# One block over sixteen sequences: ScalarE's Silu table loaded two steps later, down's third part between score groups, GpSimd's differences ahead of its results

## The chip, the cores and the metric

The kernel runs on one core of a Trainium2 chip. The metric is the device time of one launch in microseconds (us), the median of several runs. A launch computes all sixteen sequences.

## What is computed

The input x is 16 sequences of 512 tokens of 128 features, fp32. Each token is normalised over its features (`xn`). Two branches use it. The first is a block with a recurrent mixer (4 heads of 64, 16 states each) and a gated feed-forward network of width 352:

```python
h = x + _mixer(_rmsnorm(x, norm1_w), in_proj_w, conv_w, conv_b, A_log, dt_bias, D, out_proj_w)
hn = _rmsnorm(h, norm2_w)
ffn = jax.nn.silu(hn @ gate_w.T) * (hn @ up_w.T) @ down_w.T
return h + ffn
```

The second is a matmul with token-wise int8 quantised inputs, followed by a Silu:

```python
xn = _layernorm(x, axis=-1)
s = _L0_attn_ref(xn, ...)
g = _silu(_L0_ffn_ref(xn, weight_q, weight_scale, bias))
x = x + s * g
```

## The kernel before, in words

Sequences are worked in eight pairs, 1,024 tokens each (`T`, eight tiles of 128 tokens, `NT`). The program is fully unrolled and written by hand: each engine has its own list of instructions, in the order in which the code stands, and engines wait for each other only by semaphores. A function `stage(k, par)` for each engine runs for k = -1 to 7. Stage k finishes pair k (mixer outputs, projection, feed-forward, result) and at the same time prepares pair n = k + 1 and starts the front of pair k + 2. Stage -1 holds the weight loads and the front of pair 0, stage 7 (`last_stage`) only pair 7.

The recurrence is computed in chunks of 128 tokens. TensorE makes score blocks (`scores`, L555, many 32-row matmuls into W1 for the first two heads and W2 for the others), VectorE masks them (`mask_scores`, L1288), TensorE multiplies them with the transposed u (`outputs_within`, L583), makes the chunk states (`state_terms`, L568), VectorE scans these (`advance_state`, L1298), and TensorE adds what the states give (`outputs_from_state`, L597). Then come skip and gate on VectorE (L1306, L1316), the output projection (L605), the addition of the mixer to h (`add_mixer`, L1322), squares of h on ScalarE (`squares`, L957), its root on GpSimd (L379), the normalised h on VectorE (L1340) and its transposition on TensorE (L649), which ScalarE copies to SBUF (`evacuate_hnT`, L961).

The feed-forward width of 352 is cut in parts of 128, 128 and 96. `gate_up` (L620) makes gate in W0 and up in W2, ScalarE makes the Silu of gate in `sg` (`gate`, L1176), VectorE multiplies to `ff` (`feed`, L1426). The third part, 96 wide, is packed: 64 rows of each sequence side by side in the two halves of the array (L627) and 32 rows of each quarter in its four strips (L630), so that Silu and product of that part work on 768 columns instead of 1,024. `down_whole` (L667) multiplies the first two parts, `down_rest` (L676, L685) the packed third. `add_down` (L1328) adds the sum to h.

At the end of a stage TensorE transposes u of the next pair into W1 and W2 (`u_to_tokens`, L537), ScalarE copies both to `uT` (`evacuate_u`, L951), and only then may scores be written into W1 and W2. A third set of work joins there: the step sizes `dt`. VectorE prepares them (`front`, L1366, L1368), ScalarE takes Exp and Ln (`softplus`, L1021, L1023), VectorE finishes them (`steps`, L1372, semaphore `dt_ready`), and ScalarE starts its chain of roots on them (`root_of_steps`, L1027).

ScalarE changes its function table three times in a stage: logarithm and exponential (L1019, in `softplus`), trigonometric (L1161), and Silu (L1178). GpSimd computes small factors, the decays' differences (L420 to L431), scaled queries and keys (L448 to L461), scale and bias of the second branch (L385, L387) and, at the end of its stage, the products and results (L479, L481). SyncE issues every DMA: the spreading of keys and queries over partitions (L278), x for the normalisation (L269) and again for the result (L284), and the output (L308).

## Time and profile before

| | us |
|---|---|
| median of 3 runs | 446.47 |
| lowest and highest of them | 446.17 and 450.24 |
| the profiled execution, whole | 448.81 |
| its span, first to last instruction | 447.0 |

The profile is of one execution, with 1.8 us outside of the span. In the order of their share of the span TensorE is busy for 91%, VectorE for 81%, ScalarE for 73%, GpSimd for 57%. Times in rows are in us from the start of the span.

### The profile page before, as it was taken

Reading aid. Unit: us, or ns where it says so; the run is one execution under the profiler, and the core shown is the slowest. Engines: PE = TensorE matmul, PEld = TensorE weight load, DVE = VectorE, ACT = ScalarE, POOL = GpSimd, SP = SyncE. Lnnn points to the kernel's source line nnn. Section 1 sums busy time; section 2 is a strip of 40 time slices with the busy share of each in tenths; the row PEclk is TensorE's granted clock in tenths of the full one; section 3 lists DMA queues with packets and bytes.
Section 4 is the critical chain, followed back from the end, with each engine's and each line's share of the span. In section 5 each row is a group of like instructions: output and inputs, shape, how many; then the busy total and the mean of one; then the engine's idle time right before and its main releaser. Section 6 shows DMA issues by size and latency. Waiting matters only on the chain.

```text
span 447.0 us, 12443 instructions
## 1 busy us (share of the span) xinstructions
PE 406.7 (91%) x5204; PEld 260.9 (58%) x5204; DVE 360.8 (81%) x507; ACT 328.3 (73%) x631; POOL 252.9 (57%) x281
## 2 busy tenths in 40 slices
PE   8625799998899989998999989997999999999887
PEld 3212577367653877447753867456763677458645
DVE  6788969888688979888988989887797789854833
ACT  2599969779787779779897779778597786856231
POOL 5272960697317881498517881498515761398250
PEclk9956969999899989999999999998899999999999
DMA  5104301402132032400332032400204021400301
GB/s 192 48 9 108 84 7 53 94 1 69 39 77 65 1 97 59 94 3 25 85 79 63 0 98 59 95 0 25 80 4 96 2 80 27 95 1 4 96 2 47
DMA packets 34136, 24.18 MB, mean 54 GB/s; under 512 B 4640, under 2 KB 29472, under 8 KB 34080
## 3 DMA queue, kind: packets, MB, share of 16 engines
q1 hardware_dynamic: 34080, 23.38, 20.2%
q8 instruction: 41, 0.67, 0.7%
q14 instruction: 15, 0.12, 0.1%
HBM read 10.00 MB, written 4.19 MB: 32 GB/s over the span
## 4 chain that ended last, share of the span: by engine, by line
PE 48%; DVE 22%; ACT 12%; issue 10%; POOL 5%; SPq 1%; DMA 1%; DVEq 0%; POOLq 0%; ACTq 0%
PE W L620 10%; PE W L583 7%; PE W L555 6%; PE W L491 4%; DVE u L1277 3%; PE W L627 3%; PE Y L605 3%; PE W L597 3%; DVE bst L1227 3%; DVE bc L1366 3%; DVE u L1306 2%; PE W L720 2%; ACT hnx L957 2%; ACT L1019 2%; DVE kk L1470 2%
## 5 line engine op out<-in xcount | busy, mean ns | idle before, releaser
L379 POOL TENSOR_TENSOR hst<-hst,mhalf 128x4 f32<-128x4 f32 x16 | 17.2, 1075 | 93.2 <-ACT hnx L957 93.2
L1277 DVE SCALAR_TENSOR_TENSOR u<-W,col,u 128x1018 f32<-128x1018 f32 (+2 forms) x48 | 61.3, 1277 | 0.9
L620 PE MATMUL W<-hnT,wgu 128*128 128x512 f32 x112 | 54.7, 610 | 0.2
L1288 DVE TENSOR_TENSOR gs<-W,row 128x1024 f32<-128x1024 f32 x32 | 38.5, 1221 | 17.8 <-PE W L555 17.5
L491 PE MATMUL W<-xrT,win 128*128 128x512 f32 x96 | 49.9, 633 | 3.1 <-DVE qm L1477 3.1
L555 PE MATMUL W<-qcb,kc 32*32 32x96 f32 (+3 forms) x2048 | 35.8, 245 | 9.4 <-ACT uT L951 6.4
L555 PEld LDWEIGHTS W<-qcb,kc 32*32 32x32 f32 x2048 | 29.9, 108 | 15.7 <-issue 14.5
L583 PE MATMUL W<-gs,uT 128*64 128x128 f32 x512 | 38.9, 300 | 0.1
L1426 DVE TENSOR_TENSOR ff<-sg,W 128x1024 f32<-128x1024 f32 (+1 forms) x21 | 23.7, 1129 | 16.3 <-PE W L620 8.6
L448 POOL TENSOR_TENSOR ke<-kc,rt 128x1024 f32<-128x1024 f32 x8 | 15.8, 1971 | 36.0 <-issue 25.8
L583 PEld LDWEIGHTS W<-gs,uT 128*64 128x64 f32 x512 | 30.8, 149 | 3.9 <-issue 1.1
L620 PEld LDWEIGHTS W<-hnT,wgu 128*128 128x128 f32 x112 | 19.0, 189 | 24.0 <-issue 13.4
L458 POOL TENSOR_TENSOR qcb<-q,rt 128x768 f32<-128x768 f32 (+2 forms) x24 | 29.1, 1240 | 0.6
L667 PEld LDWEIGHTS W<-wd,ff 128*128 128x128 f32 x224 | 26.0, 192 | 4.9 <-issue 4.9
L491 PEld LDWEIGHTS W<-xrT,win 128*128 128x128 f32 x96 | 17.1, 198 | 20.0 <-issue 14.4
L1078 ACT ACTIVATE u<-u 128x1024 f32<-128x1024 f32 x16 | 17.1, 1068 | 14.7 <-DVE u L1277 14.7
L667 PE MATMUL W<-wd,ff 128*128 128x128 f32 x224 | 27.8, 278 | 0.0
L1176 ACT ACTIVATE sg<-W 128x1024 f32<-128x1024 f32 x14 | 14.3, 1025 | 18.2 <-DVE ff L1426 18.2
L1306 DVE SCALAR_TENSOR_TENSOR u<-u,col,W 128x512 f32<-128x512 f32 x32 | 22.5, 743 | 4.8 <-PE W L597 4.4
L957 ACT ACTIVATE hnx<-xnx 128x129 f32<-128x129 f32 x64 | 19.0, 299 | 9.5 <-DVE xnx L1322 9.4
L1073 ACT ACTIVATE xnx<-xa,st 128x128 f32<-128x128 f32 x56 | 22.2, 480 | 0.0
L481 POOL TENSOR_TENSOR res<-g,xf 128x512 f32<-128x512 f32 x14 | 20.7, 1480 | 1.1
(213 smaller groups left out, 1067.5 us busy)
## 6 DMA issues: line engine op xcount, KB each, us to landing
xa<-in_x SPq DMA_DIRECT2D x8, 512.0 KB, 4.0
kc<-kk SPq DMA_DIRECT2D x32, 128.0 KB, 2.4
qf<-qq SPq DMA_DIRECT2D x32, 128.0 KB, 2.4
xf<-in_x SPq DMA_DIRECT2D x8, 512.0 KB, 5.5
out<-res SPq DMA_DIRECT2D x15, 256.0 KB, 2.9
rt<-rx SPq DMA_DIRECT2D x32, 24.0 KB, 2.1
row<-in_rows SPq DMA_DIRECT2D x1, 384.0 KB, 4.3
wgu<-in_w_gu SPq DMA_DIRECT2D x1, 352.0 KB, 3.5
```

The source lines that it names most:

```text
L458: TT(qc[:, :, i, SUB * (i + 1):].rearrange(blocks, t=SUB), q0b[:, :, i + 1:, :], later.unsqueeze(3).broadcast_to([P, NT, NSUB - 1 - i, SUB ...
L491: return mm(W[:, SEQ * b:SEQ * b + SEQ], w, xrT[:, par, b, TAPS - 1:], start=True, stop=True)
L555: last[e] = mm(W[s0:s0 + SUB, SEQ * e + P * j + s0:SEQ * e + P * j + P], kc[r, CB * b + j, s0:s0 + SUB], qc[r, CB * b + j, i, s0:], start= ...
L583: i_ = mm(W0[DH * e:DH * e + DH, SEQ * c_ + P * j:SEQ * c_ + P * j + P], uT[:, CB * b + j, DH * hh:DH * hh + DH], gs[:, hh, P * j:P * j + ...
L620: return mm(W[0:w, SEQ * b:SEQ * b + SEQ], wgu[:, which, P * f:P * f + w], hnT[:, SEQ * b:SEQ * b + SEQ], start=True, stop=True)
L667: mm(W0[:, P * j:P * j + P], ff[:, f, P * j:P * j + P], wd[:, f, :], start=first, stop=first, skip_group_check=True)
L957: A(hnx[:, j, :], xnx[:, k % 3, j, :], ACT.Square, accum_out=hst[:, 0, j:j + 1]).then_inc(h_sq, 1)
L1073: A(xn_of(m)[:, j, :], xa[:, j, :], ACT.Identity, bias=st[:, 6, j:j + 1], scale=st[:, 1, j:j + 1]).then_inc(xn_ready, 1)
L1277: V.scalar_tensor_tensor(uv, W[:].rearrange("p (b t) -> p b t", b=BP)[:, :, 0:SEQ - sh], c(C_CW + TAPS * c_ + i), uv, ALU.mult, ALU.add).t ...
L1288: V.tensor_tensor(gs[:, 2 * c_:2 * c_ + 2, :].rearrange("p e (c t) -> p (e c) t", t=P), chunks((W1, W2)[c_][:]), mask2, ALU.mult).then_inc ...
L1306: V.scalar_tensor_tensor(u[:, par, c_, tt], u[:, par, c_, tt], c(C_D + c_), W0[:, SEQ * c_:SEQ * c_ + SEQ], ALU.mult, ALU.add).then_inc(sk ...
L1426: V.tensor_tensor(ff[:, f, 0:cols_], sg[:, 0:cols_], W2[:, 0:cols_], ALU.mult).then_inc(ff_ready, 1)
```

## The change

Six things differ:

- ScalarE loads the Silu table after both `squares` and the first `evacuate_hnT`, instead of between the two `squares`. At the end of the stage it makes Silu of u's second half after `place_own_queries` and `front_tap`, copies the first half of uT, loads the logarithm table, copies the second half and then does `softplus`; before, the table and `softplus` stood ahead of both copies.
- The third part of the feed-forward is no longer packed. It is 96 rows over 1,024 columns on TensorE, ScalarE and VectorE, with 2 matmuls for each of gate and up instead of 6, and 8 in `down_rest` instead of 16.
- `down_rest` stands at the end of TensorE's stage, between the first and the second group of scores of the next pair, instead of ahead of `u_to_tokens`. `sum_squares` moves behind `outputs_within` of the second heads.
- VectorE does `front` ahead of `token_maxima`, then rounds the quantised values, masks the first scores, does `steps`, and only then `add_down`.
- GpSimd does the products of pair k - 1 (`gate_sums`) and its results (`results`) in stage k, behind the differences; before, both stood at the end of stage k - 1 ahead of them. SyncE sends the output of pair k - 1 and loads `xf` of pair k behind the keys and queries of stage k; before, at the border of the stages.
- Stage 0 has an order of its own: the scores and products on TensorE go ahead of the wait for `dt_ready`, VectorE masks two groups before `steps` and quantises pair 1 later, and ScalarE copies the keys ahead of `own_decays`.

The core of the diff:

```diff
@@ -279,9 +276,6 @@
                 n = k + 1
-                if has_cur(k):
-                    reused(sp_, res_ready, 2 * k)
-                    sp_.dma_start(xf[:], tokens(x_t, k)).then_inc(xf_in, SEM_DMA)
                 if has_next(k):
@@ -293,19 +287,23 @@
                     lanes(qf, qq, lambda a, phase: a[:, phase].rearrange("p (c t) -> p c t", t=P), qf_in)
-                    if not has_cur(k):
-                        load_x(k + 3)
-                if has_cur(k):
+                if not has_cur(k):
+                    load_x(k + 3)
+                    return
+                if not has_next(k):
+                    sp_.wait_ge(yg_ready, 4 * k + 2)
+                if not isinstance(k, int) or k > 0:
                     for b in range(BP):
-                        if not has_next(k) and b:
-                            for i in range(2):
-                                sp_.wait_ge(res_ready, 2 * k + 2 + i)
-                                c0 = CB + i * CB // 2
-                                sp_.dma_start(tokens(out_t, k, c0, CB // 2), res[:, c0:c0 + CB // 2]).then_inc(out_done, SEM_DMA)
-                            continue
-                        sp_.wait_ge(res_ready, 2 * k + b + 1)
-                        sp_.dma_start(tokens(out_t, k, CB * b, CB), res[:, CB * b:CB * b + CB]).then_inc(out_done, SEM_DMA)
+                        sp_.wait_ge(res_ready, 2 * k - 1 + b)
+                        sp_.dma_start(tokens(out_t, k - 1, CB * b, CB), res[:, CB * b:CB * b + CB]).then_inc(out_done, SEM_DMA)
+                sp_.dma_start(xf[:], tokens(x_t, k)).then_inc(xf_in, SEM_DMA)
+                if not has_next(k):
+                    for i, (first, n_) in enumerate(((0, CB), (CB, CB // 2), (CB + CB // 2, CB // 2))):
+                        sp_.wait_ge(res_ready, 2 * k + 1 + i)
+                        sp_.dma_start(tokens(out_t, k, first, n_), res[:, first:first + n_]).then_inc(out_done, SEM_DMA)
             stages(stage)
@@ -386,6 +384,23 @@
                 TT(gk[:], gk[:], row[:, R_BIAS, :].unsqueeze(1).broadcast_to([P, NT, P]), ALU.add).then_inc(g_bias, 1)
+            def gate_sums(k):
+                pool.wait_ge(g_ready, k + 1)
+                for b in range(BP):
+                    cc = slice(CB * b, CB * b + CB)
+                    pool.wait_ge(s_ready, 2 * k + b + 1)
+                    TT(g[:, cc], g[:, cc], xn_of(k)[:, cc], ALU.mult).then_inc(sg_done, 1)
+            def results(k):
+                pool.wait_ge(xf_in, SEM_DMA * (k + 1))
+                reused(pool, out_done, SEM_DMA * BP * k)
+                for b in range(BP):
+                    cc = slice(CB * b, CB * b + CB)
+                    pool.wait_ge(sg_done, 2 * k + b + 1)
+                    TT(res[:, cc], g[:, cc], xf[:, cc], ALU.add).then_inc(res_ready, 1)
             def last_stage(k):
@@ -430,8 +445,13 @@
                     nc.gpsimd.tensor_scalar(rx[:, :, MID:OWN], rx[:, :, MID:OWN], 0.0, None, ALU.min).then_inc(block_diff, 1)
-                    if has_norm(k):
-                        rms_factors(k + 2)
+                if not isinstance(k, int) or k > 0:
+                    gate_sums(k - 1)
+                if has_norm(k):
+                    rms_factors(k + 2)
+                if not isinstance(k, int) or k > 0:
+                    results(k - 1)
                 if not has_next(k):
@@ -463,22 +483,12 @@
                         scale_and_bias(n)
-                    pool.wait_ge(g_ready, k + 1)
-                    pool.wait_ge(xf_in, SEM_DMA * (k + 1))
-                    reused(pool, out_done, SEM_DMA * BP * k)
-                    for b in range(BP):
-                        cc = slice(CB * b, CB * b + CB)
-                        pool.wait_ge(s_ready, 2 * k + b + 1)
-                        TT(g[:, cc], g[:, cc], xn_of(k)[:, cc], ALU.mult).then_inc(sg_done, 1)
-                        pool.wait_ge(sg_done, 2 * k + b + 1)
-                        TT(res[:, cc], g[:, cc], xf[:, cc], ALU.add).then_inc(res_ready, 1)
             stages(stage)
@@ -620,22 +630,8 @@
                           start=True, stop=True)
-            def gate_up_rest(W, which):
-                for b in range(BP):
-                    mm(W[64 * b:64 * b + 64, 0:SEQ], wgu[:, which, 2 * P:2 * P + 64], hnT[:, SEQ * b:SEQ * b + SEQ],
-                       start=True, stop=True)
-                for q in range(4):
-                    i_ = mm(W[32 * q:32 * q + 32, SEQ:REST], wgu[:, which, 2 * P + 64:NF], hnT[:, SEQ // 2 * q:SEQ // 2 * q + SEQ // 2],
-                            start=True, stop=True)
-                i_.then_inc(gu_mm, 1)
             def gate_up(k, W, which, f):
-                if f == 2:
-                    gate_up_rest(W, which)
-                    return
                 for b in range(BP):
@@ -669,24 +665,11 @@
             def down_rest(k):
-                for i in range(CB):
-                    for b in range(BP):
-                        r, j = slice(64 * b, 64 * b + 64), CB * b + i
-                        mm(W0[:, P * j:P * j + P], ff[r, 2, P * i:P * i + P], wd[r, 3, :], start=False, stop=True,
-                           skip_group_check=True)
-                for i in range(CB):
-                    if i == CB // 2:
-                        pe.wait_ge(rest_mm, k + 1)
-                    for b in range(BP):
-                        r, j = slice(32 * (2 * b + i // 2), 32 * (2 * b + i // 2) + 32), CB * b + i
-                        t0 = SEQ + P * (i % 2)
-                        i_ = mm(W0[:, P * j:P * j + P], ff[r, 2, t0:t0 + P], wd[r, 4, :], start=False, stop=True,
-                                skip_group_check=True)
-                    if i == CB // 2 - 1:
-                        i_.then_inc(rest_mm, 1)
-                i_.then_inc(down_mm, 2)
+                for j in range(NT):
+                    i_ = mm(W0[:, P * j:P * j + P], ff[0:FT[2], 2, P * j:P * j + P], wd[0:FT[2], 2, :], start=False, stop=True,
+                            skip_group_check=True)
+                    if j % CB == CB - 1:
+                        i_.then_inc(down_mm, 1)
             def last_stage(k, par):
@@ -836,16 +819,26 @@
                 pe.wait_ge(keT_ready, 2 * k + 1)
-                sum_squares(n)
-                pe.wait_ge(dt_ready, n + 1)
-                state_terms(k, 0)
                 if k == 0:
+                    sum_squares(n)
                     pe.wait_ge(sz_ready, 3)
-                reused(pe, s_ready, 2 * k)
-                outputs_within(k, 0, 0)
-                scores(k, 1, 0)
-                outputs_within(k, 0, 1)
-                scores(k, 1, 1)
+                    pe.wait_ge(uT_ready, 2)
+                    outputs_within(0, 0, 0)
+                    scores(0, 1, 0)
+                    outputs_within(0, 0, 1)
+                    pe.wait_ge(dt_ready, 2)
+                    state_terms(0, 0)
+                    scores(0, 1, 1)
+                else:
+                    pe.wait_ge(dt_ready, n + 1)
+                    state_terms(k, 0)
+                    pe.wait_ge(s_ready, 2 * k)
+                    outputs_within(k, 0, 0)
+                    scores(k, 1, 0)
+                    outputs_within(k, 0, 1)
+                    sum_squares(n)
+                    scores(k, 1, 1)
                 outputs_from_state(k, 0)
@@ -910,8 +903,6 @@
                 down_whole(k, 1)
-                pe.wait_ge(ff_ready, 3 * k + 3)
-                down_rest(k)
                 pe.wait_ge(u_ready, 2 * n + 2)
@@ -926,6 +917,9 @@
                 scores(n, 0, 0)
+                pe.wait_ge(ff_ready, 3 * k + 3)
+                down_rest(k)
             stages(stage)
@@ -1155,8 +1150,13 @@
                 norms_of_bc(n)
-                own_decays(n)
-                evacuate_keys(k, 1)
+                if k == 0:
+                    evacuate_keys(0, 1)
+                    own_decays(1)
+                else:
+                    own_decays(n)
+                    evacuate_keys(k, 1)
                 block_decays(n)
@@ -1170,14 +1170,11 @@
                     reused(act, ff_ready, 3 * k + f)
-                    if f == 2:
-                        A(sg[:, 0:REST], W0[:, 0:REST], ACT.Silu).then_inc(gsilu, 1)
-                    else:
-                        A(sg[0:w, :], W0[0:w, :], ACT.Silu).then_inc(gsilu, 1)
-                act.preload_act_table_set("silu_and_others")
+                    A(sg[0:w, :], W0[0:w, :], ACT.Silu).then_inc(gsilu, 1)
                 squares(k, 1)
                 evacuate_hnT(k, W0[:, 0:SEQ], 0)
+                act.preload_act_table_set("silu_and_others")
                 silu_z(n, W2)
@@ -1193,14 +1190,15 @@
                     front_tokens(k + 2, par, (X, Y))
-                    silu_u(n, nxt, 1)
                     place_own_queries(n)
                     front_tap(k + 2)
+                    silu_u(n, nxt, 1)
                     silu_g(k)
                     silu_bc(k + 2)
+                    evacuate_u(n, 0, W1)
+                    act.preload_act_table_set("natural_log_exp_and_others")
+                    evacuate_u(n, 1, W2)
                     softplus(k + 2)
-                    evacuate_u(n, 0, W1)
-                    evacuate_u(n, 1, W2)
                 else:
@@ -1422,8 +1420,7 @@
                     dve.wait_ge(gsilu, 3 * k + f + 1)
-                    cols_ = REST if f == 2 else T
-                    V.tensor_tensor(ff[:, f, 0:cols_], sg[:, 0:cols_], W2[:, 0:cols_], ALU.mult).then_inc(ff_ready, 1)
+                    V.tensor_tensor(ff[0:w, f, :], sg[0:w, :], W2[0:w, :], ALU.mult).then_inc(ff_ready, 1)
                 def sum_decays():
@@ -1508,18 +1505,23 @@
                     token_stats(2)
-                    quantise(1)
                     mask_scores(0, 0, 0)
-                    steps(1)
-                    round_quantised(1)
                     return
...
                 mask_scores(k, 0, 1)
-                advance_state(k, 0)
-                sum_decays()
-                mask_scores(k, 1, 0)
+                if k == 0:
+                    steps(1)
+                    mask_scores(0, 1, 0)
+                    advance_state(0, 0)
+                    sum_decays()
+                    quantise(1)
+                    round_quantised(1)
+                else:
+                    advance_state(k, 0)
+                    sum_decays()
+                    mask_scores(k, 1, 0)
                 half_angles()
@@ -1550,17 +1552,16 @@
                 if has_norm(k):
+                    front(k + 2)
                     token_maxima(k + 2)
-                if has_norm(k):
-                    front(k + 2)
                     token_scales(k + 2)
                     quantise(k + 2)
+                    round_quantised(k + 2)
+                mask_scores(n, 0, 0)
+                if has_norm(k):
+                    steps(k + 2)
                 add_down(k, 0)
                 add_down(k, 1)
-                if has_norm(k):
-                    steps(k + 2)
-                    round_quantised(k + 2)
-                mask_scores(n, 0, 0)
             stages(stage)
```

The first place is on TensorE, from the last part of the feed-forward of pair k to the scores of pair k + 1, in stage 0 (`wd,ff` is down, `row,u` the transposition of u, `row,ke` that of keys, `qcb,kc` scores). Before:

```order
L676 MATMUL W<-wd,ff 128x128 x8
L685 MATMUL W<-wd,ff 128x128 x8
L537 MATMUL W<-row,u 128x128 x16
L542 MATMUL Y<-row,ke 128x128 x3
L555 MATMUL W<-qcb,kc 32x128 x2
```

And after the change:

```order
L663 MATMUL W<-wd,ff 128x128 x8
L547 MATMUL W<-row,u 128x128 x16
L552 MATMUL Y<-row,ke 128x128 x3
L565 MATMUL W<-qcb,kc 32x128 x2
...
L565 MATMUL W<-qcb,kc 32x32 x2
L669 MATMUL W<-wd,ff 128x128 x8
L565 MATMUL W<-qcb,kc 32x128 x2
```

L663 is `down_whole` after the change and L669 `down_rest`: 8 matmuls now stand for 16, and behind 16 pairs of score rows instead of ahead of the transpositions.

The second place is on ScalarE, around the squares of h in stage 0 (`hnx,hst` are the squares with their sums, `hnT` the transposed h, `sz` the Silu of z). Before:

```order
L957 ACTIVATE hnx,hst<-xnx 128x129 x4
L1178 ACT_TABLE_LOAD
L957 ACTIVATE hnx,hst<-xnx 128x129 x4
L961 ACTIVATE hnT<-W 128x512
L1083 ACTIVATE sz<-W 128x1024
L999 ACTIVATE u<-W,col 128x1024
L961 ACTIVATE hnT<-W 128x512
```

And after the change:

```order
L951 ACTIVATE hnx,hst<-xnx 128x129 x8
L955 ACTIVATE hnT<-W 128x512
L1177 ACT_TABLE_LOAD
L1076 ACTIVATE sz<-W 128x1024
L993 ACTIVATE u<-W,col 128x1024
L955 ACTIVATE hnT<-W 128x512
```

The load moved behind four more squares and one copy, and stays ahead of the Silu of z and of the second copy of the transposed h.

The third place is on VectorE at the end of stage 0, from the statistics of a later pair to the masks of pair 1 (`bc` and `dt` are `front` and `steps`, `hnx` and `xq` the quantising, `xnx<-W` is `add_down`, `gs` the masked scores). Before:

```order
L1248 TENSOR_REDUCE st<-xnx 128x8
L1366 SCALAR_TENSOR_TENSOR bc<-Y,col,bc 128x256 x3
L1368 TENSOR_SCALAR dt<-X,col 128x512
L1252 TENSOR_SCALAR xscl<-st 128x8
L1254 RECIPROCAL st<-xscl 128x8
L1261 TENSOR_TENSOR hnx<-xnx,st 128x8x128
L1328 TENSOR_TENSOR xnx<-W,xnx 128x4x128 x2
L1372 SCALAR_TENSOR_TENSOR dt<-X,col,dt 128x512
L1267 TENSOR_SCALAR xq<-hnx 128x1024
L1288 TENSOR_TENSOR gs<-W,row 128x1024 x2
```

And after the change:

```order
L1364 SCALAR_TENSOR_TENSOR bc<-Y,col,bc 128x256 x3
L1366 TENSOR_SCALAR dt<-X,col 128x512
L1246 TENSOR_REDUCE st<-xnx 128x8
L1250 TENSOR_SCALAR xscl<-st 128x8
L1252 RECIPROCAL st<-xscl 128x8
L1259 TENSOR_TENSOR hnx<-xnx,st 128x8x128
L1265 TENSOR_SCALAR xq<-hnx 128x1024
L1286 TENSOR_TENSOR gs<-W,row 128x1024
L1370 SCALAR_TENSOR_TENSOR dt<-X,col,dt 128x512
L1326 TENSOR_TENSOR xnx<-W,xnx 128x4x128 x2
L1286 TENSOR_TENSOR gs<-W,row 128x1024
```

`front` moved ahead of the maxima, and the rounding and one mask moved ahead of `steps` and `add_down`.

## Rows read from the trace of the kernel before

**Rows 1.** page, section 1: busy us, share of the span, instructions

```profile
PE 406.7 (91%) x5204; PEld 260.9 (58%) x5204; DVE 360.8 (81%) x507; ACT 328.3 (73%) x631; POOL 252.9 (57%) x281
```

**Rows 2.** chain that ended last: start us, us, what; one gate and up group

```profile
80.85 2.67 PE W L620 x6
...
184.58 2.67 PE W L620 x6
...
234.13 2.67 PE W L620 x6
...
386.59 2.67 PE W L620 x6
```

**Rows 3.** timeline, PE: start us, us, line, tiles [idle before <-releaser]; a stop in stage 5

```profile
311.89 0.26 PE L555 MATMUL W<-qcb,kc 32*32 32x32 f32 x2 [1.77 <-issue]
```

**Rows 4.** windows: us, busy of five engines, PEclk, DMA share, GB/s

```profile
56.00:58.00 2.00, 2.00 (x68) 1.54 (x68) 0.98 (x1) 1.90 (x5) 1.92 (x2) 0.50 0.03 8
...
116.00:118.00 2.00, 2.00 (x12) 1.08 (x12) 1.78 (x3) 1.66 (x4) 0.41 (x1) 0.50 0.06 12
312.00:314.00 2.00, 2.00 (x28) 1.15 (x27) 1.22 (x1) 1.26 (x3) 0.17 (x1) 0.50 0.46 117
```

**Rows 5.** timeline, ACT, stage 3 around the Silu table and the third part

```profile
228.90 1.28 ACT L1178 ACT_TABLE_LOAD   x1
230.19 0.31 ACT L957 ACTIVATE hnx<-xnx 128x129 f32<-128x129 f32 x1
...
234.17 0.60 ACT L961 ACTIVATE hnT<-W 128x512 f32<-128x512 f32 x1
...
244.12 0.81 ACT L1174 ACTIVATE sg<-W 128x768 f32<-128x768 f32 x1
```

**Rows 6.** timeline, PE, stage 3 and both its borders

```profile
208.60 1.90 PE L555 MATMUL W<-qcb,kc 32*32 32x128 f32 x128 [1.08 <-ACT uT L951]
...
216.23 0.92 PE L597 MATMUL W<-q,sbd 32*64 32x128 f32 x24
...
240.60 1.88 PE L620 MATMUL W<-hnT,wgu 128*128 128x512 f32 x4
242.41 1.08 PE L627 MATMUL W<-hnT,wgu 128*64 128x512 f32 x4
243.42 0.64 PE L630 MATMUL W<-hnT,wgu 128*32 128x256 f32 x8
...
246.82 1.95 PE L667 MATMUL W<-wd,ff 128*128 128x128 f32 x16
...
252.27 1.16 PE L676 MATMUL W<-wd,ff 64*128 64x128 f32 x16
253.36 1.50 PE L685 MATMUL W<-wd,ff 32*128 32x128 f32 x16
```

**Rows 7.** timeline, DVE, stage 3: mixer added to h, third product, steps

```profile
229.11 0.69 DVE L1322 TENSOR_TENSOR xnx<-W,xnx 128x512 f32<-128x512 f32 x1 [0.35 <-PE W L605]
...
246.03 0.95 DVE L1426 TENSOR_TENSOR ff<-sg,W 128x768 f32<-128x768 f32 x1 [1.10 <-PE W L630]
...
257.13 0.75 DVE L1372 SCALAR_TENSOR_TENSOR dt<-X,col,dt 128x512 f32<-128x512 f32 x1
```

**Rows 8.** timeline, PE, start of stage 0

```profile
53.72 0.54 PE L568 MATMUL X<-uT,keT 128*32 128x64 f32 x24 [1.90 <-DVE dt L1372]
```

**Rows 9.** timeline, DVE, stage 0: first chunk states of the second sequence

```profile
67.21 0.56 DVE L1298 TENSOR_TENSOR_SCAN sbd<-rho,X 128x192 f32<-128x192 f32 x1 [1.36 <-PE X L568]
```

**Rows 10.** timeline, PE, from stage 6 to the last one

```profile
407.34 1.90 PE L555 MATMUL W<-qcb,kc 32*32 32x128 f32 x128
...
410.04 2.13 PE L583 MATMUL W<-gs,uT 128*64 128x128 f32 x32
```

**Rows 11.** timeline, ACT, at the same place

```profile
406.17 1.94 ACT L951 ACTIVATE uT<-W 128x1024 f32<-128x1024 f32 x2
```

**Rows 12.** DMA issues, 300 to 320 us: count, KB each, us to landing

```profile
xf<-in_x SPq DMA_DIRECT2D x1, 512.0 KB, 5.4
```

14 lines of the change are left out of this document (6 added, 8 removed).

## The prediction

> **What bounds the kernel now.** I read the shares first: TensorE is busy for 91% of the span and no other engine is near it [rows 1]. Then the chain of waits, for the length of a stage: the same gate and up group starts at 80.85 in stage 0 and at 386.59 in stage 6, six stages in 305.74 us, so 50.96 us each, but stage 2 to 3 takes 49.55 (234.13 - 184.58) [rows 2]. Then TensorE's timeline in that undisturbed stage. It has one wait worth the name: 1.08 us ahead of the scores, for ScalarE's copy of uT [rows 6]. The reader is to see that the stage is a ring of short hand-overs with TensorE nearly always at work, so that a delay of another engine counts only where TensorE then has nothing to do.
>
> The slower stages are a second matter. In stage 5 TensorE stops for 1.77 us in the middle of the scores, with no semaphore to blame [rows 3], and behind it the granted clock is 0.50, which is 1.2 GHz, though TensorE is busy for all of that time [rows 4]. The same half clock shows in stage 1 at 116 to 118 and in stage 0 at 56 to 58 [rows 4], there after a wait of 1.90 us for `dt` [rows 8]. An undisturbed stage would be about 49.1 (stage 2 to 3 less some 0.45 of such stops, my reading of its timeline). So 305.74 - 6 x 49.1 = 11.1 us of stops and half clock lie in the six stages.
>
> **Stage 0's own order.** Today TensorE has the first scores done and waits 1.90 for `dt` [rows 8]. In the new order `dt` is asked for only after two products and one more group of scores, which have their inputs. VectorE masks at once instead of quantising first (1.2 to 1.5). By a walk with the durations of the rows, the second sequence's chunk states, scanned at 67.21 now [rows 9], come at 63.0, and at 64.2 if the next gap, about 1.5 us ahead of its products, brings a stretch at 1.2 GHz in its turn. I take -3.5 us; both ends are -2 (only the wait goes) and -4.5.
>
> **The Silu table.** Now the load starts at 228.90 and the squares of the second half follow at 230.19 [rows 5]. Their input is ready at 229.11 + 0.69 = 229.80 [rows 7]. So of the 1.28 us of the load 0.9 lies in a gap of ScalarE and 0.39 on the path. Behind the first copy of hnT there is no gap: the whole 1.28 pushes the Silu of z, the tap of u and the second copy of hnT, which starts at 234.17 now [rows 5]. The first copy itself waits for TensorE's transpositions and hardly gets earlier. TensorE's up matmuls need W2 free (Silu of z) and its second half needs that hnT: it gets two new gaps of about 0.8 us and is 1.16 us late behind them, and another 0.25 for the next Silu. This speaks against the change. The bounds: 0 if something else holds TensorE there anyway, 1.4 if all of it counts. The row also bears on a rule: the squares start 0.01 us behind the load's end, so the load costs its 1.28 us and nothing around it [rows 5]. The Trainium skill (ScalarE: Activation LUTs, "What ACT_TABLE_LOAD costs") puts 1.38 us of drain on each change of table besides the 1.283 of the load. The trace agrees with the load and not with the drain.
>
> **The unpacked third part.** Two half-width matmuls took 1.01 (242.41 to 243.42) and the four strips 0.6, some 1.6 us; a full pair, four records, takes 1.8 from start to start (240.60 to 242.41), or 1.7 without the change of shape behind it [rows 6]. That is +0.15 for gate and the same for up. VectorE's product took 0.95 for 768 columns [rows 7] and grows by 256 columns, +0.26; the Silu of 0.81 [rows 5] grows by +0.2. `down_rest` took from 252.27 to 254.8, 2.5 us; eight full matmuls take 1.9 (246.82's sixteen records are eight matmuls) [rows 6], so -0.6. TensorE's work falls by 0.3 us in a stage, but what grows lies ahead of the convolution and of `front`, so VectorE arrives there 1.85 us later than now (1.34 from the table and the hand-overs, 0.26 product, the rest TensorE's).
>
> **The border of the stages.** With `down_rest` out of the way, TensorE would transpose u at once, and ScalarE copies the first half ahead of the table, so the wait of 1.08 [rows 6] goes: the first scores start some 1.9 us earlier than now against a shift of 1.6 carried in. But `softplus` now stands behind a copy, the table and the second copy, and `steps` behind quantising, rounding and a mask. `dt`, finished at 257.13 now [rows 7], comes at about 259.6, and the sum of down is asked for directly behind. So TensorE meets two small waits there, 0.2 for `dt` and 0.75 for `add_down`, and makes `down_rest` in between. Its first product from the states, at 216.23 now [rows 6], so 265.78 one stage on, comes at 265.95. The walk ends with keys copied 0.65 later and the next output projection, and with it the next mixer sum, 0.55 later. A stage without stops is then 49.55 + 0.5 = 50.05 against 49.1. Bounds: 48.9 (table free) to 50.5.
>
> **GpSimd, SyncE.** The differences start as soon as VectorE's sum is there; they waited for it already, so no gain. The moved products and results (5.5 us) fall into 9 us in which GpSimd waits for the squares of h, and cost 0; without that cover they would cost the squares' root at most 0.6. `xf` (512 KB, 5.4 us to land [rows 12]) and the outputs move from the scores, TensorE's densest instructions, to the gate and up matmuls. If they feed the stops [rows 3], these shrink.
>
> **Into the last stage.** There TensorE has no front work. It is late by 1.6, ScalarE's copies (406.17 now [rows 11]) follow two scalings and come 1.8 late, TensorE waits nearly 2 us for them, and then `down_rest`, 1.9 us, stands between the scores and the products, which need the whole sum of down: these start at 413.4 instead of 410.04 [rows 10]. +3.3 us, bounds 1.5 and 5 (a half-clock stretch behind the gap).
>
> **The sum.** From the profiled execution: 448.81 - 3.5 (stage 0) - 305.74 + 6 x 50.05 (= 300.3) + 3.3 = 443.2 without any stop or half clock. I keep half of the 11.1 us of now, 5.5: outputs and `xf` are elsewhere and a `down_rest` spreads the scores, but new gaps of TensorE come in. 448.7 us. The execution profiled is 2.3 above the median of 446.47; as the sum takes out what made it slow (its stops) before it adds a share, I count the result as that of a median run. That is +0.5%, no difference that a measurement of this kernel can tell (about 1%).
>
> The Trainium skill (Runtime: NRT & Kernel Launch, "Instruction fetch mechanics") says that the fetch of instructions hides behind the pace of issue. The stop of 1.77 us with no semaphore is no proof of a fetch, but nothing else that the trace shows explains it. If it is one, the trace doesn't agree; if the rule holds, the move of the outputs is worth nothing and the 5.5 us stay nearer to 11.
>
> **Rivals.**
> - *The table's new place costs nothing* (rows for: ScalarE has free time, 73%; against: the copy of hnT starts behind work without a gap). Then 448.7 - 6 x 1.1 = 442, and with the stops gone 437 to 438. Faster, from a saving of 1.1 us in a stage on.
> - *The clock falls in the new gaps.* Two gaps of 0.8 us within 2.5 us, in each stage, are about as much as the one of 1.77 or 1.90 behind which the clock was 0.50. A stretch at half clock costs half its length; the three seen are 2 us and more [rows 4], 3 to 4 us with what is around them, so 1.7 each. In half of seven stages this gives 448.7 + 6 = 455, in all 460. It decides from two such stretches on. Against: the 1.08 wait of each stage mostly brought no fall.
> - *A drain with each load* would be another 1.38 laid on the path in each of seven stages: 448.7 + 9.7 = 458. The row speaks against it.
> - *The border gains nothing, and `dt` is the next wait*: if `dt` comes another 1 us later, 6 us more, 454. For it: three pieces of work were put ahead of it on two engines.
>
> **Chances.** Forecast, within 1% (442.0 to 450.9): 0.43. Faster, table free or all stops gone together with a better stage 0: 0.22. Slower: clock in the gaps 0.20, `dt` 0.12, drain 0.03, together 0.35. The range of 440 to 457 leaves out the ends of both.
>
> **What would show it.** Right: hnT's second copy about 1.2 us later behind the same mixer sum; TensorE's gaps of 0.8 ahead of the second half of gate; scores without a wait for uT; 50.0 us in an undisturbed stage; products of the last stage late by 3. Wrong: an undisturbed stage below 49.3 or above 51; half clock at the same place of each stage; stage 0 not shorter by 2 us or more.

## The result, and the profile after

| | before | after |
|---|---|---|
| median of 3 runs, us | 446.47 | 462.95 |
| lowest and highest | 446.17 and 450.24 | 461.59 and 463.58 |
| profiled execution, its span | 448.81, 447.0 | 463.58, 461.8 |

The ratio is 1.034 with a 95% interval of 1.0245 to 1.0429: slower by about 15 us. The forecast was 448.7, and its range ended at 457. Executions of one kernel fall into a fast and a slow state; medians here are of all runs of a kernel, ratios of the fast ones alone.

The page of after, sections 1 and 4 (busy shares; then the chain that ended last, by engine). The second row of section 4 has no partner in [rows 1]: before, the same shares were PE 48%, DVE 22%, ACT 12%.

```profile
PE 408.2 (88%) x4980; PEld 264.1 (57%) x4980; DVE 369.6 (80%) x507; ACT 331.1 (72%) x631; POOL 262.0 (57%) x281
...
PE 46%; DVE 29%; ACT 12%; issue 9%; POOL 2%; DMA 1%; DVEq 0%; ACTq 0%; POOLq 0%
```

TensorE has nearly the busy time of before (406.7) in a longer span, so it waits more. VectorE and GpSimd are the engines that grew: 8.8 and 9.1 us more busy time with the same numbers of instructions. VectorE also has 7 points more of the chain. The wider third product explains some 1.8 of its 8.8. The rest is instructions that the change didn't touch.

The chain of after, the same gate group of stages 2 and 3, as in [rows 2]:

```profile
187.87 1.98 PE W L630 x4
...
239.46 1.98 PE W L630 x4
```

Stage 2 to 3 takes 51.59 where it took 49.55. The others take the same 51.6, but for 51.9 from stage 5 to 6: there is not one stop of TensorE on `issue` left in them, where before there were six, 4.9 us together, such as that of [rows 3]. So every stage lost 2.5 us against the 49.1 of an undisturbed one, and the vanished stops, with the half clock behind them, gave 11 back over six stages (6 x 2.5 = 15, of which 4.2 are left).

The timeline of before in stage 3, VectorE's two rows that the next paragraph reads:

```profile
219.03 1.29 DVE L1316 TENSOR_TENSOR u<-u,sz 128x512 f32<-128x512 f32 x2
...
223.61 0.69 DVE L1453 TENSOR_TENSOR th<-th,rk 128x513 f32<-128x513 f32 x1
```

The timeline of after in stage 3, GpSimd and VectorE first, then ScalarE and TensorE:

```profile
219.80 2.77 POOL L393 TENSOR_TENSOR g<-g,xnx 128x512 f32<-128x512 f32 x2
220.78 2.34 DVE L1314 TENSOR_TENSOR u<-u,sz 128x512 f32<-128x512 f32 x2
...
226.01 2.96 POOL L402 TENSOR_TENSOR res<-g,xf 128x512 f32<-128x512 f32 x2
226.15 1.67 DVE L1450 TENSOR_TENSOR th<-th,rk 128x513 f32<-128x513 f32 x1
...
229.06 1.28 DVE L1314 TENSOR_TENSOR u<-u,sz 128x512 f32<-128x512 f32 x2
230.39 2.05 PE L615 MATMUL W<-wo,u 128*128 128x128 f32 x16 [1.26 <-DVE u L1314]
...
234.90 0.60 ACT L955 ACTIVATE hnT<-W 128x512 f32<-128x512 f32 x1 [0.41 <-PE W L645]
235.51 1.28 ACT L1177 ACT_TABLE_LOAD   x1
236.81 1.02 ACT L1076 ACTIVATE sz<-W 128x1024 f32<-128x1024 f32 x1
237.88 1.12 PE L630 MATMUL W<-hnT,wgu 128*128 128x512 f32 x2 [0.36 <-ACT sz L1076]
238.81 0.60 ACT L955 ACTIVATE hnT<-W 128x512 f32<-128x512 f32 x1
239.46 1.98 PE L630 MATMUL W<-hnT,wgu 128*128 128x512 f32 x4 [0.46 <-ACT hnT L955]
```

Two places can be seen. The two multiplications of u by `sz` take 2.34 at 220.78, beside GpSimd's products, and 1.28 at 229.06, where GpSimd rests: same line, same shape. The addition on `th` (the angles) takes 1.67 beside GpSimd's results, where it took 0.69. These slowed pairs of rows stand in stages 1 to 6, the slowed additions in stages 1 to 5. Behind both, TensorE waits 1.26 for u ahead of the second output projection. Then the table: 1.28 between the copies of hnT, and TensorE with its two gaps, 0.36 and 0.46. The second mixer sum starts at 232.48 and the second copy of hnT 6.33 later; before these were 229.11 and 234.17, 5.06 apart [rows 5, 7].

The timeline of after, TensorE, at the border into stage 3 and then from stage 6 into the last stage, as in [rows 6] and [rows 10]:

```profile
207.91 1.06 PE L565 MATMUL W<-qcb,kc 32*32 32x128 f32 x64 [0.40 <-ACT uT L945]
208.90 2.05 PE L669 MATMUL W<-wd,ff 96*128 96x128 f32 x16
...
212.28 0.54 PE L578 MATMUL X<-uT,keT 128*32 128x64 f32 x24 [0.33 <-DVE dt L1370]
213.32 1.09 PE L593 MATMUL W<-gs,uT 128*64 128x128 f32 x16 [0.50 <-DVE xnx L1326]
...
416.26 1.06 PE L565 MATMUL W<-qcb,kc 32*32 32x128 f32 x64 [1.34 <-ACT uT L945]
417.25 3.54 PE L669 MATMUL W<-wd,ff 96*128 96x128 f32 x16
420.72 1.92 PE L565 MATMUL W<-qcb,kc 32*32 32x128 f32 x64
...
423.36 3.68 PE L593 MATMUL W<-gs,uT 128*64 128x128 f32 x32
```

The border is as it was walked: the wait for uT falls from 1.08 to 0.40, and small ones for `dt` (0.33) and for the sum of down (0.50) come. At the end, `down_rest` takes 3.54 where it takes 2.05 at 208.90. The windows of after say why (us, busy time of five engines, TensorE's clock, DMA share, GB/s):

```profile
419.00:421.00 2.00, 2.00 (x31) 1.78 (x35) 0.87 (x2) 0.00 (x0) 1.17 (x2) 0.50 0.00 0
```

TensorE's granted clock is 0.50 (1.2 GHz) from about 417 to 427, behind the gaps of 0.72 (ahead of the transpositions of u, at 412.24) and of 1.34. These gaps alone don't bring it: a_tiny, below, has the same two and runs there at full clock.

Cut at the start of stage 0's and stage 6's second output projection and at the last stage's first product, the 14.8 us between the two profiled executions lie so: up to stage 0's projection +1.9 (73.7, now 75.6), the six stages from there +4.2 (305.7, now 309.9), from there to the first product +7.2 (30.6, now 37.9), and the last stage +1.5.

### The profile page after: what moved, and what is told of

The parts are those of the page before. It is cut to its first block, busy times and chain, and to the rows that moved or that the text cites. A ratio compares the mean times of both kernels' runs of the same rounds, so it can differ in the third digit from the quotient of the medians.

```text
span 461.8 us, 11997 instructions
## 1 busy us (share of the span) xinstructions
PE 408.2 (88%) x4980; PEld 264.1 (57%) x4980; DVE 369.6 (80%) x507; ACT 331.1 (72%) x631; POOL 262.0 (57%) x281
## 4 chain that ended last, share of the span: by engine, by line
PE 46%; DVE 29%; ACT 12%; issue 9%; POOL 2%; DMA 1%; DVEq 0%; ACTq 0%; POOLq 0%
PE W L630 14%; PE W L501 6%; PE W L593 5%; PE W L565 4%; PE W L615 4%; DVE gs L1286 3%; DVE u L1304 3%; DVE u L1314 3%; DVE bst L1225 2%; DVE th L1450 2%; ACT u L993 2%; DVE u L1275 2%; PE W L703 2%; ACT L1177 2%; ACT hnT L955 2%
## 5 line engine op out<-in xcount | busy, mean ns | idle before, releaser
L630 PE MATMUL W<-hnT,wgu 128*128 128x512 f32 (+1 forms) x168 | 82.0, 610 | 6.4 <-ACT hnT L955 3.2
L630 PEld LDWEIGHTS W<-hnT,wgu 128*128 128x128 f32 (+1 forms) x168 | 27.5, 180 | 44.0 <-issue 24.4
L377 POOL TENSOR_TENSOR hst<-hst,mhalf 128x4 f32<-128x4 f32 x16 | 19.5, 1218 | 56.4 <-ACT hnx L951 56.4
L1423 DVE TENSOR_TENSOR ff<-sg,W 128x1024 f32<-128x1024 f32 (+1 forms) x21 | 25.6, 1217 | 22.4 <-PE W L630 22.4
L593 PE MATMUL W<-gs,uT 128*64 128x128 f32 x512 | 37.5, 294 | 5.7 <-DVE xnx L1326 3.0
L565 PE MATMUL W<-qcb,kc 32*32 32x128 f32 (+3 forms) x2048 | 34.7, 238 | 3.3 <-ACT uT L945 3.3
L435 POOL TENSOR_TENSOR ekq<-big 128x512 f32<-128x512 f32 x8 | 9.4, 1174 | 49.1 <-DVE big L1428 49.0
L1173 ACT ACTIVATE sg<-W 128x1024 f32<-128x1024 f32 (+1 forms) x21 | 21.5, 1023 | 18.9 <-DVE ff L1423 17.1
L663 PEld LDWEIGHTS W<-wd,ff 128*128 128x128 f32 x224 | 26.0, 192 | 4.9 <-issue 4.9
L663 PE MATMUL W<-wd,ff 128*128 128x128 f32 x224 | 27.8, 278 | 0.0
L1314 DVE TENSOR_TENSOR u<-u,sz 128x512 f32<-128x512 f32 x32 | 26.9, 880 | 0.0
L615 PE MATMUL W<-wo,u 128*128 128x128 f32 x128 | 16.9, 287 | 8.3 <-DVE u L1314 8.3
```

The lines of the kernel that those rows point to most:

```text
L565: last[e] = mm(W[s0:s0 + SUB, SEQ * e + P * j + s0:SEQ * e + P * j + P], kc[r, CB * b + j, s0:s0 + SUB], qc[r, CB * b + j, i, s0:], start= ...
L593: i_ = mm(W0[DH * e:DH * e + DH, SEQ * c_ + P * j:SEQ * c_ + P * j + P], uT[:, CB * b + j, DH * hh:DH * hh + DH], gs[:, hh, P * j:P * j + ...
L615: i_ = mm(W[:, P * j:P * j + P], u[:, par, c_, SEQ * b + P * j:SEQ * b + P * j + P], wo[:, c_, :], start=(c_ == 0), stop=(c_ == 1))
L630: return mm(W[0:w, SEQ * b:SEQ * b + SEQ], wgu[:, which, P * f:P * f + w], hnT[:, SEQ * b:SEQ * b + SEQ], start=True, stop=True)
L663: mm(W0[:, P * j:P * j + P], ff[:, f, P * j:P * j + P], wd[:, f, :], start=first, stop=first, skip_group_check=True)
L1314: V.tensor_tensor(u[:, par, c_, tt], u[:, par, c_, tt], sz[:, c_, tt], ALU.mult).then_inc(yg_ready, 1)
```

## The experiments

"Stage" is the time between the second output projections of two neighbouring stages without a stop, from the timeline; for the b_ kernels, whose stages differ, it is the shortest. The kernels of a block share their runs of the kernel before, whose median was 446.86, 450.51, 448.15 and 448.3 in the four blocks. Names beginning with a_ start from the changed kernel, with b_ from the kernel before; a_tiny and c_best_tiny leave out most of the outputs.

| kernel | median, us | ratio to before, 95% | stage, us |
|---|---|---|---|
| after | 462.95 | 1.0245 to 1.0429 | 51.60 |
| a_tiny | 452.44 | 1.0044 to 1.0138 | 50.28 |
| a_pool_back | 469.25 | 1.0326 to 1.0616 | 53.1 to 54.0 |
| a_table_back | 452.61 | 1.0039 to 1.0143 | 50.33 |
| a_pack | 460.1 | 1.0175 to 1.0345 | 51.16 |
| b_sp_late | 444.35 | 0.9834 to 0.9972 | 49.1 |
| b_table_late | 457.13 | 1.0092 to 1.0315 | 50.31 |
| b_unpack | 457.72 | 1.012 to 1.0322 | 50.15 |
| b_pool_sp_late | 457.17 | 1.0137 to 1.0315 | 51.6 |
| a_last_back | 459.76 | 1.0223 to 1.0372 | 51.59 |
| a_table_pack | 449.51 | 0.9992 to 1.0097 | 49.90 |
| a_best | 446.99 | 1.0003 to 1.0082 | 49.91 |
| b_sp_stage0 | 445.71 | 0.99 to 1.0005 | 49.1 |
| c_best_tiny | 438.4 | 0.9755 to 0.9892 | 48.60 |
| c_res_behind | 450.91 | 1.0054 to 1.0171 | 50.72 |
| b_sp_late_again | 441.9 | 0.9773 to 0.9974 | 49.1 |

**First block: the changed kernel with one suspect taken away.** a_tiny keeps GpSimd's instructions in place and makes them small:

```diff
-                    TT(g[:, cc], g[:, cc], xn_of(k)[:, cc], ALU.mult).then_inc(sg_done, 1)
+                    cc = slice(CB * b, CB * b + 1)
+                    TT(g[:, cc, 0:8], g[:, cc, 0:8], xn_of(k)[:, cc, 0:8], ALU.mult).then_inc(sg_done, 1)
...
-                    TT(res[:, cc], g[:, cc], xf[:, cc], ALU.add).then_inc(res_ready, 1)
+                    TT(res[:, cc, 0:8], g[:, cc, 0:8], xf[:, cc, 0:8], ALU.add).then_inc(res_ready, 1)
```

> The changed kernel with GpSimd's products and results of pairs 0 to 6 cut to 8 columns of one token tile each (the rest of those outputs is left out; the output DMAs stay). Theory S (VectorE's skip, gate and angle operations are slowed by GpSimd working beside them, 2.34 us instead of 1.29 and 1.67 instead of 0.69 in a stage, and this delays the sum of the mixer): a stage from 51.6 to about 50.1, the kernel from 463 to about 453. Rival T (the loss of a stage is the Silu table and the late dt, GpSimd only happens to be there): within 2 us of 463.

The timeline of a_tiny at the same place of stage 3, and at the last hand-over:

```profile
218.12 1.29 DVE L1316 TENSOR_TENSOR u<-u,sz 128x512 f32<-128x512 f32 x2
...
223.12 0.69 DVE L1452 TENSOR_TENSOR th<-th,rk 128x513 f32<-128x513 f32 x1
...
226.43 2.05 PE L617 MATMUL W<-wo,u 128*128 128x128 f32 x16
...
407.21 2.05 PE L671 MATMUL W<-wd,ff 96*128 96x128 f32 x16
```

Both rows of VectorE are at 1.29 and 0.69 again and TensorE's wait of 1.26 is gone: 1.32 us in a stage and 10.5 us of the median. VectorE's busy time falls from 369.6 to 357.9. TensorE's other waits in a stage stay as they were, to 0.01 us (0.19, 0.37, 0.45, 0.40, 0.33, 0.50 and 0.15 in after). Nor does VectorE wait for a result of GpSimd's there: in after its rows from 218.32 to the u that TensorE waits for follow each other without idle time. So GpSimd's moved work, though it sits in GpSimd's free time, is paid by VectorE. Two limits: `down_rest` of stage 6 is back at 2.05 in the profiled execution, so a part of the 10.5 is half clock that didn't come in this kernel; and the kernel before wasn't run with the same work left out, so the 1.32 is the price of that work at its new place, not the difference between two places.

a_pool_back puts products and results back to the end of GpSimd's stage, the rest of the change kept:

```diff
-                if not isinstance(k, int) or k > 0:
-                    gate_sums(k - 1)
                 if has_norm(k):
                     rms_factors(k + 2)
-                if not isinstance(k, int) or k > 0:
-                    results(k - 1)
...
+                    gate_sums(k)
+                    results(k)
```

> The changed kernel with GpSimd's products and results back at the end of its stage, ahead of the differences; SyncE stays late. Theory S: the gate operation is back at 1.29 us, worth 1.5 us in a stage, but the differences wait for add_down, the products and the results (some 5 us from 213.3), so they start 2 us later than 216.06 and ScalarE's exponentials with them; together 0 to 6 us faster. Rival T: the wait of the differences counts alone, 6 to 12 us slower.

It is slower still. The timeline of a_pool_back at the start of stage 3:

```profile
213.99 2.33 POOL L393 TENSOR_TENSOR g<-g,xnx 128x512 f32<-128x512 f32 x2 [3.31 <-DVE xnx L1324]
...
219.67 1.52 POOL L435 TENSOR_TENSOR ekq<-big 128x512 f32<-128x512 f32 x1
...
223.74 0.62 PE L766 MATMUL Y<-identb,xq 128*128 128x128 bf16 x8 [2.31 <-ACT keT L939]
```

In the changed border the sum of down comes late, the products wait 3.31 for it, and the differences stand behind them and the results: 219.67 where after has 216.06. TensorE then waits 2.31 for the keys. VectorE's pair by `sz` is back at 1.32 and its addition at 0.69, and the stage is longer all the same. So in the new border the old place of this work costs more than the sharing at the new one.

a_table_back and a_pack undo the table's place and the unpacking:

```diff
+                act.preload_act_table_set("silu_and_others")
                 squares(k, 1)
                 evacuate_hnT(k, W0[:, 0:SEQ], 0)
-                act.preload_act_table_set("silu_and_others")
```

> The changed kernel with the Silu table loaded between the two squares again. My step of 1.16 us in a stage: 7 stages, 7 to 8 us faster (455). Rival (TensorE has other work there and what is late is dt and the mixer's sum): under 2 us.

The timeline of a_table_back, ScalarE:

```profile
230.45 0.60 ACT L955 ACTIVATE hnT<-W 128x512 f32<-128x512 f32 x1
...
233.11 0.60 ACT L955 ACTIVATE hnT<-W 128x512 f32<-128x512 f32 x1
```

The two copies of hnT are 2.66 apart instead of 3.91: 1.27 us in a stage, all of the load. The median falls by 10.3, more than 7 x 1.27 = 8.9: from stage 6 to 7 this kernel takes 52.42 where after takes 55.07, a gain of 2.65. The half clock is not what went: `down_rest` of stage 6 still takes 3.66, and the granted clock is 0.50 from about 406 to 417.

a_pack restores `gate_up_rest`, the packed `down_rest` and the 768 columns:

```diff
+                if f == 2:
+                    gate_up_rest(W, which)
+                    return
```

> The changed kernel with the packed third part (6 matmuls for gate and for up, 16 for down_rest, 768 columns). Theory: 0.3 us of TensorE less ahead of the convolution, 0.26 less on VectorE, but 0.6 more in down_rest, which stands between the scores where TensorE waits for dt anyway: 1 to 4 us faster. Rival: down_rest's 0.6 is on the path, 0 to 3 us slower.

0.44 in a stage, 2.9 in the median. Its interval overlaps that of after, so the median alone shows no gain; the length of the stage does.

**Second block: the kernel before with one part of the change.** b_sp_late has only SyncE's new order (outputs of pair k - 1 and `xf` of pair k behind the keys and queries, as in the diff above).

> The kernel before with only SyncE's new order: outputs of pair k - 1 and the loading of xf for pair k behind the keys and queries of stage k. Theory D (the output and xf transfers slow TensorE's instruction supply among the scores): the stops without a semaphore (4.9 us in the trace of before) and the half clock behind them go, stages of 49.1 to 49.6 throughout, 7 to 10 us faster than before (437 to 440). Rival (the stops hang on where TensorE's dense instructions stand, and down_rest between the score groups removed them in the changed kernel): stops as before, within 3 us of 446.5.

The chain of b_sp_late, one gate group of stages 5 and 6:

```profile
328.39 2.67 PE W L621 x6
...
377.49 2.67 PE W L621 x6
```

49.10, the undisturbed stage. It isn't 49.1 to 49.6 throughout, as was expected: the six stages take 49.4, 50.2, 50.4, 49.8, 49.1 and 49.1. TensorE's stops on `issue` are two with 1.6 us here, against six with 4.9. This single part makes the kernel faster, by about 1%. The other traces don't bear out that it works through the stops, or that the transfers cause them. With the old order of transfers the stops sum to 4.9 (before), 2.3 (b_table_late) and 3.8 (b_unpack); with the late order to 1.6, 2.6 (the same kernel again), 0.7 (b_sp_stage0) and 3.7 (b_pool_sp_late). The two groups overlap. The longest stop of b_pool_sp_late came with nothing else under way: from 311.5 to 315.3 its queues moved one packet of 16 KB, on the queue of instructions. Its timeline:

```profile
315.32 0.26 PE L568 MATMUL W<-qcb,kc 32*32 32x32 f32 x2 [1.72 <-issue]
```

What does part the traces is the border: ten kernels start from the changed one, counting after itself, and their stops sum to 0 in seven and to 0.2 to 0.5 in three. The rival of this run's expectation, that the stops hang on where TensorE's dense instructions stand, fits that better. No run moved `down_rest` alone, so it isn't shown. Where the 1% of b_sp_late comes from stays open.

b_table_late has only the table's new place, the reverse of the diff above.

> The kernel before with only the Silu table moved behind both squares and the first copy of hnT. If its price is the same in both surroundings, 1.26 us in each of seven stages (what the changed kernel gave back when it was undone): 8 to 10 us slower, 455 to 457. Rival (the price came only together with the late dt of the changed kernel): under 4 us.

+1.2 in a stage, as in the changed kernel. The table's price in a stage doesn't depend on the rest.

b_unpack has only the unpacked third part, in the old border.

> The kernel before with only the third part unpacked. Packing it in the changed kernel gave 0.44 us in a stage. Here down_rest stands ahead of the transposition of u, on TensorE's path, and eight matmuls for sixteen save 0.6 there, against 0.3 on TensorE and 0.26 on VectorE ahead: between 2 us faster and 1 us slower. Rival (only the product's and Silu's length counts): 3 us slower.

A miss: +1.0 in its shortest stage. Its profile is of the longest of its four runs (462.91), so 1.0 is a rough figure; the wait below is 2.28 to 2.33 in each of its six borders. Its timeline at one:

```profile
373.73 1.90 PE L555 MATMUL W<-qcb,kc 32*32 32x128 f32 x128 [2.28 <-ACT uT L935]
```

The 0.6 us that `down_rest` saves turns into waiting, and more: TensorE waits 2.28 for uT instead of 1.08 [rows 6]. The rows suggest why, and no run parts it: VectorE's convolution stands behind the longer product, and ScalarE waits 2.24 for it where before it waited 1.85.

b_pool_sp_late has GpSimd's order (in the old border) and SyncE's:

```diff
-                    if has_norm(k):
-                        rms_factors(k + 2)
+                if not isinstance(k, int) or k > 0:
+                    gate_sums(k - 1)
+                if has_norm(k):
+                    rms_factors(k + 2)
+                if not isinstance(k, int) or k > 0:
+                    results(k - 1)
```

> The kernel before with GpSimd's products and results behind its differences one stage later, and SyncE's order with it. Theory S: VectorE's gate and angle operations are slowed as in the changed kernel, 1.2 to 1.5 us in a stage; against b_sp_late 8 to 10 us slower. Rival (in this kernel the differences start earlier by the work moved, and that pays for it): within 2 us of b_sp_late.

Its timeline in stage 6:

```profile
375.53 2.34 POOL L396 TENSOR_TENSOR g<-g,xnx 128x512 f32<-128x512 f32 x2
376.88 3.22 DVE L1329 TENSOR_TENSOR u<-u,sz 128x512 f32<-128x512 f32 x2
377.82 3.40 POOL L405 TENSOR_TENSOR res<-g,xf 128x512 f32<-128x512 f32 x2
380.25 2.02 PE L618 MATMUL Y<-wo,u 128*128 128x128 f32 x16 [1.30 <-DVE u L1329]
```

Here one pair of multiplications meets products and results both: 3.22 instead of 1.29. In stages 1 to 4 the pair takes 2.0 to 2.1 and the addition on `th` 1.64; in stage 5 both are at full speed, but a scan ahead of them takes 2.30 instead of 1.22, and the one after it 1.31 instead of 0.43. GpSimd's order is the only edit against b_sp_late, and the median is 13 us higher: 2.5 in an undisturbed stage, and 2.1 more of stops, which is within their spread.

**Third block: the last hand-over, stage 0, and two parts together.** a_last_back puts `down_rest` of stage 6 back ahead of `u_to_tokens`:

```diff
                 down_whole(k, 1)
+                if not has_norm(k):
+                    pe.wait_ge(ff_ready, 3 * k + 3)
+                    down_rest(k)
```

> The changed kernel with down_rest ahead of the transposition of u in stage 6 alone. From stage 6 to the last one the changed kernel lost 5.8 us up to the first product and 7.4 with it. Theory (down_rest between the score groups stands on the path there, and its gap brings the half clock over scores, down_rest and products): down_rest runs in TensorE's wait for uT, 5 to 7 us faster, 456 to 458, no half clock around 420. Rival (ScalarE's late copy of uT is the cause): 0 to 2 us faster.

3.2 us, less than expected, and within the overlap of the two intervals; from stage 6 to 7 the profiled execution gains 3.8. a_table_pack is a_table_back and a_pack together, a_best is that with a_last_back.

> The changed kernel with the Silu table back and the third part packed. If both prices are independent (10.3 and 2.9 us): 450, a stage of 49.9. If they share one chain (the third part only counts where ScalarE is late by the table): 452.

> All three undone: Silu table, packed third, down_rest of stage 6. What is left of the change is the border, GpSimd's and SyncE's order and stage 0. Sum of the prices: 444 to 445, as fast as the kernel before, with a stage of 49.9 that has no stops. Rival: not under 448, as the last hand-over's loss is ScalarE's.

a_table_pack: -13.4 where the two apart gave 10.3 and 2.9, so they add up. a_best came 2 to 3 us above its expectation, and its ratio of 1.0042 is that of a_table_pack, 1.0044. Its first product of the last stage comes at 409.38 and that of a_table_pack at 409.07, so without half clock the place of `down_rest` is worth nothing there. What a_last_back had gained was half clock: there the scores of that place take 1.90 for all 128 records, in after 1.06 and 1.92 for two halves. Which kernel gets the stretch isn't explained: after, a_table_back and a_pack have it (10 us each), a_tiny and a_table_pack do not, and all five wait 1.34 for uT ahead of it.

b_sp_stage0 is b_sp_late with stage 0's own order on all three engines.

> The kernel before with SyncE's late order and stage 0's new order. Against b_sp_late (444.4) my walk gave 3.5 us for stage 0; the trace of the changed kernel showed VectorE's rounding and half angles slowed there (1.44 and 1.55 us instead of 0.7 each) and the products of the second sequence waiting 2.6 us for the skip. Theory S (that work of VectorE beside GpSimd's differences takes it back): within 1.5 us of b_sp_late. Rival (it was the longer half clock at the start of that execution): 3 us faster.

The timelines of b_sp_late (old order in stage 0):

```profile
56.01 0.68 DVE L1268 TENSOR_SCALAR xq<-hnx 128x1024 bf16<-128x1024 f32 x1
...
59.49 1.06 POOL L421 TENSOR_TENSOR ekq<-big 128x512 f32<-128x512 f32 x1 [3.43 <-DVE big L1432]
60.45 0.74 DVE L1437 SCALAR_TENSOR_TENSOR sr<-dt,omega,sr 128x512 f32<-128x512 f32 x1
...
65.82 0.55 DVE L1299 TENSOR_TENSOR_SCAN sbd<-rho,X 128x192 f32<-128x192 f32 x1 [0.98 <-PE X L569]
```

and of b_sp_stage0 (new order):

```profile
60.17 1.96 POOL L421 TENSOR_TENSOR ekq<-big 128x512 f32<-128x512 f32 x1 [4.55 <-DVE big L1447]
61.24 1.44 DVE L1283 TENSOR_SCALAR xq<-hnx 128x1024 bf16<-128x1024 f32 x1
62.60 1.54 DVE L1452 SCALAR_TENSOR_TENSOR sr<-dt,omega,sr 128x512 f32<-128x512 f32 x1
...
65.99 1.97 PE L584 MATMUL W<-gs,uT 128*64 128x128 f32 x16 [2.60 <-DVE u L1322]
68.83 0.55 DVE L1314 TENSOR_TENSOR_SCAN sbd<-rho,X 128x192 f32<-128x192 f32 x1 [1.03 <-PE X L569]
```

The rounding to `xq` that stood ahead of GpSimd's differences now falls beside them: 1.44 instead of 0.68, and the step behind it 1.54 instead of 0.74, GpSimd's own 1.96 instead of 1.06. That is 1.6 us of slowed rows on VectorE. More comes from the quantising's multiplication (hnx, 1.20): in b_sp_late it stands at 51.14, where VectorE had nothing else to do, and in b_sp_stage0 VectorE idles for 1.73 there and multiplies at 60.01, ahead of the masks and of u. The second sequence's chunk states come 3 us later instead of 3 earlier, and the second output projection at 75.65 instead of 72.34. Over all traces the new order has it at 73.0 to 75.7 and the old one at 70.7 to 73.7, leaving out b_unpack with 77.7. The median of 445.71 against 444.35, from two blocks, can't tell this.

**Fourth block: what is left.**

> The changed kernel with the table between the squares, the third part packed and the last stage's down_rest ahead of u, as in a_best, and GpSimd's products and results of pairs 0 to 6 cut to 8 columns (these outputs are left out). It asks whether the new border gains anything when everything that cost is gone, and whether the costs add up. If they add: an undisturbed stage of 49.9 - 1.3 = 48.6, below the 49.1 of the kernel before, and about 9 us less than a_best, 437 to 438. If VectorE's slow rows were hidden once the table is back: a stage of 49.9 and 446 to 447.

48.60 in a stage (271.29 to 319.89), as the sum said. So the new border by itself is worth at most 0.5 us against 49.1: c_best_tiny leaves out the products and results of GpSimd, and the 49.1 has them. With most of the outputs left out, 438.4 is no time of a kernel that could be used.

c_res_behind is a_best with one move:

```diff
-                if not isinstance(k, int) or k > 0:
-                    results(k - 1)
                 if not has_next(k):
+                    results(k - 1)
                     last_stage(k)
...
                         factors_of_h(k, b)
+                if not isinstance(k, int) or k > 0:
+                    results(k - 1)
```

> a_best with only GpSimd's results (g + xf) moved behind the root of h's squares, where it then waits 3.7 us for the keys; the products stay. Nothing is left out. Theory (it matters beside which VectorE work GpSimd runs): the add of th goes back from 1.67 to 0.69, the product with sz stays at 2.34; of the 1.3 us in a stage some 0.3 to 0.98 come back, 2 to 7 us, so 440 to 445 where a_best has 447. Rival: VectorE's hnx, qq or the next convolution are slowed there instead, or ke comes late: 447 or more.

Its timeline, stage 3:

```profile
222.46 0.69 DVE L1486 TENSOR_TENSOR th<-th,rk 128x513 f32<-128x513 f32 x1
...
231.38 2.94 POOL L403 TENSOR_TENSOR res<-g,xf 128x512 f32<-128x512 f32 x2
231.44 1.75 DVE L1373 TENSOR_TENSOR hnx<-xnx,hst 128x512 f32<-128x512 f32 x1 [0.90 <-POOL hst L378]
233.12 2.29 DVE L1516 TENSOR_TENSOR qq<-trig,qm 128x1024 f32<-128x1024 f32 x1
233.25 0.66 PE L660 MATMUL W<-row,hnx 128*128 128x128 f32 x4 [1.25 <-DVE hnx L1373]
```

The rival came true. `th` is back at 0.69, and now the normalised h takes 1.75 instead of 0.69 and `qq` 2.29 instead of 1.22. TensorE waits 1.25 for that h, and the stage is 0.8 longer. GpSimd's time was free at both places; what differs is which of VectorE's rows run beside it.

> The kernel before with only SyncE's late order once more, now beside the two others on one chip: 0.99 of the kernel before, as in its first run (444.35 against 450.5). If the new border with GpSimd placed better beats it, the next change starts from there; if not, this is the best order found.

It came in at 441.9, 0.9874 of the kernel before. Both intervals of this kernel lie below 1, and with all outputs computed no kernel of this study has a lower median. Its stops are five with 2.6 us.

## Why the prediction was wrong

**The step that failed** is "the moved products and results (5.5 us) fall into 9 us in which GpSimd waits for the squares of h, and cost 0". Its cover was looked for on GpSimd's own queue and the price was on VectorE's: 1.3 us in each stage (a_tiny), where the median fell by 10.5 with the half clock that went too; 2.5 in a stage and 13 in all in the old border (b_pool_sp_late). The rows to see it were in the trace of before: there the differences, queries and results ran beside VectorE too, and `xr<-xnx,st` took 1.93 on average where it takes 1.45 in after. Before, these slowed rows lay off TensorE's path; the change put them on it. The Trainium skill (SBUF — State Buffer, "Who interferes with whom") says that a VectorE instruction with two SBUF inputs contends with a GpSimd instruction that reads SBUF, and one with a single input outside its fast modes doesn't. The rows agree: u by `sz`, `th`, `sr`, `qq` and hnx were slowed, and the masking of TensorE's scores, with one input from its accumulators, stayed at 1.22. That rule spoke against this change and wasn't weighed.

It isn't the only step that failed. Against the terms of the sum the profiled execution is longer by 5.4 up to stage 0's second projection, by 4.1 over the six stages (stops included), by 3.9 from there to the last stage's first product, and by 1.5 behind it.

**Stage 0, -3.5.** Wrong in sign: +1.9. The walk took the quantising for work that could be put off. Its multiplication of 1.20 had run where VectorE idled, and TensorE waited for `dt` soon after [rows 8]; put off, it delays the masks and u, and another 1.6 us are rows slowed beside GpSimd's differences (b_sp_stage0). TensorE then waits 2.60 for u. That split is read from rows; no run took the sharing away in stage 0.

**The table, +1.16 in a stage.** Right, with its mechanism: the second copy is 1.27 later behind the same sum, and taking it back gave 1.27. The gaps forecast at 0.8 each are 0.36 and 0.46. In all it cost 10.3, 2.2 more than seven steps of 1.16; the excess lies in the hand-over into the last stage. The load starts 0.01 us behind the copy ahead of it and what follows starts 0.02 us behind the load, so nothing speaks for the drain here either.

**The third part.** The terms stand each; together they cost 0.44 in the changed border. In the old border they cost about 1.0, which my list of terms didn't have: there the wait for uT grows (2.28 instead of 1.08).

**The border.** The walk held: wait for uT 0.40, for `dt` 0.33 (forecast 0.2), for the sum 0.50 (forecast 0.75), first product from the states early. The border is worth -0.5 at most (c_best_tiny). Taken apart, the undisturbed stage is 49.1 + 1.27 + 1.3 + 0.44 - 0.5 = 51.6, which is what it measured; forecast 50.05. Without GpSimd's 1.3 that sum is 50.3, so the missing term is GpSimd's.

**Stops, half of 11.1 left.** They went altogether in after. The reason given, that outputs and `xf` feed them, isn't borne out: 3.7 us of stops came in b_pool_sp_late with the late transfers, and none or at most 0.5 in any kernel with the new border. Here the sum was 5.5 too high, and it is luck that this error hid a part of the others. The guess that a stop is a fetch of instructions has rows for it: all 29 stops in the traces have a 16 KB transfer on the instruction queue 2.3 to 3 us ahead of TensorE's restart. If they are fetches, these aren't hidden.

**The last stage, +3.3.** The mechanism was right, the size wrong: the first product comes 7.2 later behind stage 6's projection. Of that 2.4 is TensorE at 1.2 GHz (1.5 in `down_rest`, 0.9 in the scores), and another 1.5 follows in the products themselves (3.68 for 2.13). Without it the delay would be 4.8 for the forecast 3.3, so the size of the plain delay was off too. My upper bound of 5 had one such stretch in it, but not on top of VectorE's lateness and the table's.

**The rivals.** The clock did not fall in the gaps of each stage, `dt` was no large wait, and no drain was seen. The time came out beyond all of them, since none of them let one engine slow another.

## What to carry to other kernels

Idle time of GpSimd is not free time. Before work is moved on it, list what VectorE does in that window, and price each VectorE instruction that reads two tensors from SBUF at two to two and a half times its time if TensorE waits behind it (1.67 for 0.69 here, 3.22 for 1.29 at worst). Before an instruction is put off, look whether it was free where it stood. And when a bundle of changes is slow, try its parts one by one: here the part meant as an accompaniment, the later outputs and `xf`, was the only one with a gain clear of the noise.

## What the runs showed of the hardware

- VectorE and GpSimd beside each other lose on both sides. Two multiplications 1.29 to 2.34 (after) and 3.22 (b_pool_sp_late), an addition 0.69 to 1.67, `qq` 1.22 to 2.29; GpSimd's difference 1.06 to 1.96 (stage 0), its two products 2.33 to 2.77. The masks of scores, with one input from TensorE's accumulators, kept their 1.22.
- Two kinds of row with a single input were slowed as well: `xq` (128x1024 to bf16) 0.68 to 1.44 in stage 0, and `rk` (128x513) 0.43 to 1.31 in b_pool_sp_late. At full speed they take 0.7 and 0.8 ns for a column, where `qq` and `th` take 1.2 and 1.3.
- TensorE's stops without a semaphore, among and just behind its 32-row scores, come with the queue of instructions: 29 stops of 0.17 to 1.78 us in ten traces, and each has one 16 KB transfer on that queue 2.3 to 3 us ahead of the restart. Such transfers come without a stop too. Data transfers beside them aren't needed: the stop of 1.72 in b_pool_sp_late had none.
- The same waits of TensorE may or may not be followed by half clock: 0.72 and 1.34 us ahead of the last stage brought 10 us of it in after and none in a_tiny.
